# Second attention of a two-layer block: the maxima's score products cut in three equal pieces, two thin products made full, one output product moved

### What is the reference?

```python
kv = jnp.concatenate([xn @ Wkv.T, ln @ Wlkv.T], axis=1)
...
qn = rmsnorm(q, qn_g) * SCALE
kn = rmsnorm(k, kn_g)
attn = jnp.einsum('bhid,bhjd->bhij', qn, kn)
full_mask = jnp.pad(mask, ((0, 0), (0, m)), constant_values=True)
attn = jnp.where(full_mask[:, None, None, :], attn, -jnp.finfo(attn.dtype).max)
attn = jax.nn.softmax(attn, axis=-1)
out = jnp.einsum('bhij,bhjd->bhid', attn, v)
return out.transpose(0, 2, 1, 3).reshape(b, m, INNER) @ Wo.T + bo
```

### What does the change do?

1. `maxima` makes three products of 370 columns, each into its own bank, starting at key 0, 366 and 732. The reduction reads the first 369 columns of each bank in one instruction (1107 elements in place of 1101).
2. `minus` spreads each column of `negm` over 128 stationary columns, so that the same row of maxima comes out on all 128 rows.
3. The mask product L1002 runs over all 128 rows. For this `mask_no` is set to nought on all rows but the first by one more VectorE instruction in the set-up.
4. In steps 1 to 6 the last `joined` (tile 7) moves from the end of unit 13 to unit 14, between that unit's `scores` and `values`.

```diff
+        THIRD_AT = (S + SK) // 3 // 2 * 2
+        THIRD = S + SK - 2 * THIRD_AT
...
-                    last = mm(TP[:, 0:SK], k_dup[0:1, 0, :], mask_no[0:1, b * SK:(b + 1) * SK], start=False, stop=True)
+                    last = mm(TP[:, 0:SK], k_dup[:, 0, :], mask_no[:, b * SK:(b + 1) * SK], start=False, stop=True)
...
-                for a, w in ((0, 512), (512, 512), (S, SK + SK % 2)):
-                    last = mm(banks[:, o + a:o + a + w], q_hi[b][:, t * P:(t + 1) * P], k_hl[b][:, a:a + w], start=True, stop=True)
+                for c in range(3):
+                    last = mm(banks[:, o + c * 512:o + c * 512 + THIRD + 1], q_hi[b][:, t * P:(t + 1) * P],
+                              k_hl[b][:, c * THIRD_AT:c * THIRD_AT + THIRD + 1], start=True, stop=True)
...
-                    last = mm(TP[DH:DA, j * P:(j + 1) * P], negm[:, half * 4 + j:half * 4 + j + 1], ident_b[:], start=True, stop=True)
+                    last = mm(TP[:, j * P:(j + 1) * P], negm[:, half * 4 + j:half * 4 + j + 1].to_broadcast([P, P]), ident_b[:], start=True, stop=True)
...
+                    if q == 6 + TB and not first and not last:
+                        joined(n - 1, h_last, out_at, TB - 1)
                     values(n, b, q)
...
-                    if 6 <= q < 6 + TB and not first and not last:
+                    if 6 <= q < 5 + TB and not first and not last:
                         joined(n - 1, h_last, out_at, q - 6)
...
+                link(v.tensor_scalar(mask_no, mask_no, ident[:, 0:1], None, ALU.mult))
...
-                v.tensor_reduce(negm[:, t:t + 1], banks[:, o:o + S + SK], AX.X, ALU.max, negate=True).then_inc(s['a_mx_free'], 1)
+                thirds = banks[:, o:o + 3 * 512].rearrange("p (c n) -> p c n", c=3)[:, :, 0:THIRD]
+                v.tensor_reduce(negm[:, t:t + 1], thirds, AX.XY, ALU.max, negate=True).then_inc(s['a_mx_free'], 1)
```

More of the change, by code:

```diff
@@ L393, in program @@
         HEAD0_MAX = 4 * 512
+        THIRD_AT = (S + SK) // 3 // 2 * 2
+        THIRD = S + SK - 2 * THIRD_AT
+        assert THIRD_AT <= THIRD <= 511 and THIRD % 2 == 1 and 2 * THIRD_AT + THIRD + 1 <= KW
         NSC = 2 * NH
```

### What did one profiled run look like?

The page is one execution under the profiler, slowest core; times in us unless marked ns, Lnnn a source line. Parts: engine busy times, 40 slices in busy tenths (PEclk is TensorE's granted clock), DMA queues, the critical chain, the costliest instruction groups (busy, mean ns, idle before and its releaser), DMA issues.

```text
span 930.7 us, 14992 instructions
## 1 busy us (share of the span) xinstructions
PE 870.6 (94%) x4295; PEld 611.3 (66%) x4300; DVE 631.0 (68%) x1274; ACT 532.4 (57%) x851; POOL 388.8 (42%) x334
## 2 busy tenths in 40 slices
PE   9977789889999999999999999999999999999992
PEld 4635455544555545555467787878888888888881
DVE  5788987856557557456388779856666666666666
ACT  2558885455675665765555534326666666666650
POOL 2144455434775746656505645612222222222210
PEclk9999999999999999999999999999999999999996
DMA  9500000019469578568564200078711288526405
GB/s 305 113 1 1 0 1 1 1 43 367 176 232 352 183 288 335 195 281 315 227 249 173 121 1 1 13 287 368 280 63 34 65 339 339 223 81 260 110 17 181
DMA packets 49909, 154.07 MB, mean 166 GB/s; under 512 B 6266, under 2 KB 24438, under 8 KB 44236
## 3 DMA queue, kind: packets, MB, share of 16 engines
q1 hardware_dynamic: 46124, 144.25, 41.3%
q0 software_dynamic: 3744, 9.31, 3.2%
HBM read 97.85 MB, written 56.62 MB: 166 GB/s over the span
## 4 chain that ended last, share of the span: by engine, by line
PE 68%; DVE 16%; ACT 6%; issue 4%; DMA 2%; POOL 2%; SPq 1%; DVEq 0%; ACTq 0%; POOLq 0%
PE banks L1043 12%; PE banks L1294 8%; PE banks L1296 8%; PE banks L1295 8%; PE banks L1012 4%; PE banks L1035 3%; PE banks L1036 3%; PE banks L1331 2%; PE banks L1333 2%; PE banks L1332 2%; PE banks L1307 2%; PE banks L950 2%; PE banks L916 1%; PE banks L999 1%; PE banks L1057 1%
## 5 line engine op out<-in xcount | busy, mean ns | idle before, releaser
L1043 PE MATMUL banks<-wexp 128*65 128x512 f32 (+1 forms) x288 | 148.1, 595 | 3.3 <-ACT wexp L1608 3.3
L674 POOL TENSOR_TENSOR cv_hl<-wexp,cv_hl 128x1024 fp32r<-128x1024 f32 x45 | 108.5, 2419 | 55.0 <-ACT cv_hl L1585 54.4
L1294 PE MATMUL banks<-ring,x_hi 128*128 x312 | 127.4, 408 | 0.0
L1296 PE MATMUL banks<-ring,x_lo 128*128 x312 | 122.1, 391 | 0.0
L1295 PE MATMUL banks<-ring,x_hi 128*128 x312 | 122.0, 391 | 0.0
L1608 ACT ACTIVATE wexp<-banks 128x512 f32<-128x512 f32 x128 | 76.5, 600 | 69.2 <-PE banks L1036 68.8
L2097 DVE TENSOR_REDUCE small<-banks 128x1 bf16<-128x1101 f32 x64 | 83.7, 1307 | 38.5 <-PE banks L1012 38.5
L1744 ACT ACTIVATE banks<-wexp 128x1024 f32 x72 | 73.5, 1020 | 47.7 <-DVE aux L2488 47.7
L1722 ACT ACTIVATE aux<-banks 128x512 f32<-128x512 f32 x78 | 46.7, 598 | 61.2 <-PE banks L1296 45.2
L1035 PE MATMUL banks<-q_hi,k_hl 128*128 128x512 f32 x144 | 74.3, 516 | 1.7 <-ACT q_lo L1576 1.0
L1296 PEld LDWEIGHTS banks<-ring,x_lo 128*128 128x128 f32 x312 | 58.6, 188 | 13.1
(11 more groups left out here) (373 smaller groups left out, 2186.6 us busy)
## 6 DMA issues: line engine op xcount, KB each, us to landing
wsplit<-cv_hl SPq DMA_DIRECT2D x45, 1024.0 KB, 8.0
ring<-wsplit SPq DMA_DIRECT2D x32, 1280.0 KB
wexp<-in_L_ffn_w SPq DMA_DIRECT2D x40, 512.0 KB, 5.9
wexp<-in_expert_biases SPq DMA_DIRECT2D x8, 1152.0 KB, 6.5
ring<-wsplit SPq DMA_DIRECT2D x4, 1024.0 KB, 8.3
wexp<-moe_y SPq DMA_DIRECT2D x7, 512.0 KB, 5.9
wexp<-in_L_ffn_sw SPq DMA_DIRECT2D x5, 512.0 KB, 10.2
x_sb<-in_x SPq DMA_DIRECT2D x4, 512.0 KB, 7.8
```

The costliest lines, as they stand in the source:

```text
L674: g.tensor_tensor(sides(hl[:, PIECE:2 * PIECE]), raw, sides(hl[:, 0:PIECE]).bitcast(f32), ALU.subtract).then_inc(s['cv_lo'], 1)
L1043: mm(pb[5 + half][0:DA, :], vh[b][0:w, c, :], pT[q % 3][0:w, :], start=c == 0, stop=c == len(KTILES) - 1).then_inc(s['a_pv'], 1)
L1294: mm(o[:], x_hi[u][:, kc, :], hi, start=kc == 0 and not primed, stop=False, skip_group_check=primed)
L1296: last = mm(o[:], x_lo[u][:, kc, :], hi, start=False, stop=primed and kc == KC - 1, skip_group_check=primed)
```

### How fast was the old version?

| | |
|---|---|
| median of three runs | 934.14 us |
| span of the profiled execution, first to last instruction | 930.7 us |
| TensorE, busy | 870.6 us (94%) |
| VectorE, busy | 631.0 us (68%) |
| ScalarE, busy | 532.4 us (57%) |
| second attention, first to last `values` product | 198.4 to 475.9 us |

### Did it help?

The kernel now needs 0.67% less time.

The changed kernel takes 928.36 us (median of four runs, 928.13 to 929.09) against 934.14, a ratio of 0.9933 with a 95% interval of 0.9919 to 0.9947: 5.8 us faster by the medians and 6.3 by the ratio (5.0 to 7.6), where 5.7 was forecast.

What follows compares the result with a forecast made beforehand. The loop of products, reduction and semaphores was taken to bound units with maxima, TensorE the others. The terms +0.5 - 1.7 - 2.3 - 2.2 = -5.7 us turned 934.14 into 928.4 us, range 926 to 931.

Steps and rivals of the forecast that it cites:

- Part 1: Three maxima products of 370 columns: at most 0.02 us more a turn over 49 turns, taken as +0.5 us (0 to 1.0).
- So 0.80 becomes 0.81: In units with maxima, time from first load to reduction in us: third product enters earlier but is longer, costing 0.01.
- Part 2: Mask product over 128 rows: array no longer empties, 0.31 us less a step, counted five and a half times: -1.7 us.
- Part 3: Row of maxima at step end: full-width loads taken under `values`, second copy 0.32 us earlier, seven steps: -2.3 us.
- Part 4: Last output product moved: scores fill a 0.49 us gap, 0.46 won in 4.8 of six steps: -2.2 us (0 to -2.8).
- The clock: Half-speed stretch over 476 to 486 us, after the attention, may stay, vanish or grow: at most 1.7 us either way.
- the offset of 3.4: Whole kernel: median of the runs taken to stand 3.4 us above the profiled span, before and after the change.
- Slow load: Row of maxima: the spread column loads slowly, so Part 3 gives only -0.1 us; total 930.6 us, chance 0.13.
- unchanged gaps: Thin products are not why the array empties, so Part 2 and Part 3 give nothing: 932.4 us, chance 0.08.
- TensorE leading: TensorE leads units with maxima, so each of 49 turns falls by 0.075 us: 924.2 us in all, chance 0.06.
- the slow reduction: Reduction pays its fixed part per piece, 2 x 0.14 us more in 49 turns: 942.1 us, chance 0.08.
- The write-back: ScalarE's wait for free buffers is the real bound, so Part 2 and Part 4 vanish: 932.3 us, chance 0.09.

Runs made afterwards that it cites:

- the part stands alone: The kernel before with only the mask product widened to 128 rows and its extra set-up instruction: 933.2 us, ratio 0.9984.
- the changed kernel's second profile: The changed kernel run again, with one register of ScalarE and one of TensorE clamped in the experts: 927.6 us, ratio 0.9929.
- The four parts measured alone: The kernel before with one change each: equal maxima pieces 935.3 us, full-row mask product 933.2, spread maxima columns 932.4, later output product 932.9.
- the three compared above: Unused products in TensorE's pauses: kernel before 931.5 us, changed kernel 925.0, changed kernel without the three equal pieces 925.3.

### Why was the prediction right, and where its steps were off?

The total came out as forecast (928.36 for 928.4), and so did the steps in which nothing else happens. Of the forecast's 5.7 us, steps 1, 2, 4, 5 and 6 should bring some 5.0 by its terms (35 turns of part 1, five steps of parts 2 and 3, all of part 4); they are 5.07 us shorter in the profile. Step 3 is 0.68 shorter, but it moves by more than that by itself.

- **What bounds the units.** Right: the loop of products, reduction and semaphores paces the units with maxima, and TensorE the others.
- **Part 1.** Right in kind, undersized. The step "So 0.80 becomes 0.81" and "6 ns" made 0.016 a turn, which is 0.8 us in 49 turns, and the text then took +0.5. Measured: 0.017 to 0.021 a turn, so 0.8 to 1.0 us, the upper end it had kept. (Over all turns, the median from load to reduction goes from 0.806 to 0.817 us. The text's own 0.01 comes from rounding; its figures without it give 0.003.) That the third load's 0.075 goes into waiting was right.
- **Part 2.** Right: 0.30 to 0.31 a step, and partly lost where a later unit waits for the write-back (step 2 when the part stands alone).
- **Part 3.** Right: 0.055 between loads, 0.24 at the entry of the scores, 0.32 a step on average (the text made 2.3 of 7 x 0.32 = 2.24). The load of a spread column is no slower than the product ahead of it. By the rule of the Trainium skill named there (*TensorE: Matmul & The Clock Gate*, "LDWEIGHTS (loading the stationary operand)") a load of 128 columns would cost 107 ns, an estimate from its formula; the trace does not agree for these bfloat16 loads, which stand 55 ns apart.
- **Part 4.** Right: 0.45 in steps 1, 4, 5 and 6 and 0.39 in step 2 make 2.2; step 3 gave nothing, as assumed. That one was chance: in the changed kernel's second profile unit 13 of step 3 is 1.80 us, against 2.32 before.
- **The clock, and the offset of 3.4.** Right only by luck. The forecast span was 925.0, the profiled one is 926.5. Time less span is 1.7 us in the changed kernel's runs, and 1.7 to 1.9 in those of the experiments. The other 1.7 was no constant: the profiled execution of before had run step 0 at full clock, its usual runs (median span 932.4 to 932.8) most likely do not. Since the changed kernel has the slow stretch as well, the offset cancelled. The text looked for a moving stretch behind the attention, worth at most 1.7 us. That one is absent from the changed kernel's profile (clock 1.00 over 464 to 484 us), and nothing came of it: from the last `values` to the end both profiles need 455.46 us. The stretch that mattered lay at the start of the attention.
- **The rivals.** Slow load, unchanged gaps, TensorE leading and the slow reduction are out. The write-back is a true mechanism but not the bound: it swallowed what part 4 won in step 3 of the first profile, and takes back gains in one to three steps when a part stands alone. The four parts measured alone make 4.0 us and not 5.7.

### What carries over to other kernels?

Keep the products of one stream in one shape class: here a product over 64 rows or columns, or one, among full ones cost more than one over 65 or 128, and a spread or zero-padded operand makes it full at no cost that shows here. Where a unit waits for another engine, look for work of the next unit that can stand in the gap. Before adding terms to one profiled execution, hold its span and clock against the other runs: a stretch at half clock that it lacks, or has alone, can be as large as the terms.

### What the hardware did that was not expected

TensorE's granted clock fell to 1.2 GHz around the start of step 0, where TensorE has three short pauses. In the timeline of the changed kernel:

```profile
194.31 0.40 PE L1029 MATMUL banks<-ident_b,small 128*128 128x128 bf16 x4 [0.68 <-ACT q_lo L1582]
195.43 0.47 PE L1039 MATMUL banks<-q_hi,k_hl 128*128 128x512 f32 x1 [0.72 <-issue]
...
197.79 1.97 PE L1047 MATMUL banks<-wexp 128*65 128x512 f32 x2 [1.20 <-ACT wexp L1614]
```

The pair of `values` products behind the last one takes 1.97 us where it takes 1.02 at full clock. But the clock had fallen before that pause: 0.88 over 192 to 198 us means 1.44 us at half speed, so it fell at about 196.6, when the first four score products ended. In all nine profiles with the slow stretch it fell behind the second pause, and in seven of them ahead of the third. So in these seven the longest pause cannot be the cause; which of the other two matters was not tried. In the profile of before the same three pauses stand and the clock stayed at 2.4 GHz, so the fall is likely after them and not certain. Nine products of no use in the three pauses kept the clock up in all four kernels that had them and won 2.0 to 3.5 us in the three compared above.

And there was a sharp step between 64 and 65: one row more in the mask product took 0.30 us off a unit.
